# Expert stage: VectorE computes the remainders of all six weight pieces of an expert, GpSimd of none

## What was changed

The two remainders of an expert's down weights are computed by VectorE in the expert's first block, one ahead of that block's `y` and one behind it. GpSimd's loop body is left with the scatter alone.

```diff
@@ vector, phase_b
+        def rest_of_dn(e, slot, pieces):
+            for i in pieces:
+                dve.wait_ge(dn_hi, DN_PIECES * e + i + 1)
+                rest_of_piece(dve, dn_piece(slot, i), dn_split)
+
         def body(n, slot, e, j, has_next, in_first):
             if has_next[0]:
                 with in_first():
...
             times_up(n, 1)
             x_rest(n + 1)
             a_rest(0, 2 * n + 2)
+            with in_first():
+                rest_of_dn(e, slot, range(DN_PIECES // 2))
             y(n)
+            with in_first():
+                rest_of_dn(e, slot, range(DN_PIECES // 2, DN_PIECES))
@@ gpsimd, phase_b
         def body(n, slot, e, j, has_next, in_first):
-            with in_first():
-                for i in range(DN_PIECES):
-                    pool.wait_ge(dn_hi, DN_PIECES * e + i + 1)
-                    rest_of_piece(pool, dn_piece(slot, i), dn_split)
             scatter(n)
```

## What the kernel has to compute

```python
# x: (16, 128, 256), E, K, H, I = 8, 2, 256, 1024
x = x + tanh(g_xattn[0]) * xattn(layernorm(x), ctx, ctx, mask, ...)
h = layernorm(x)
bids = sigmoid(einsum('bsh,eh->bse', h, conf_w) + conf_b) * wealth
top_bids, selected = top_k(bids, 2)
combine = sum(one_hot(selected, 8) * softmax(top_bids)[..., None], axis=2)
def ffn(gw, uw, dw):                      # (1024,256), (1024,256), (256,1024)
    return (silu(h @ gw.T) * (h @ uw.T)) @ dw.T
x = x + tanh(g_ffn[0]) * einsum('ebsh,bse->bsh', vmap(ffn)(gate_w, up_w, down_w), combine)
```

## Baseline

| what | value |
|---|---|
| median of 3 runs | 555.74 us (555.51 to 556.62) |
| profiled execution, its own time | 556.19 us |
| its span in the trace | 554.5 us |
| TensorE matmul busy | 501.8 us, 90% |
| VectorE busy | 287.6 us, 52% |
| ScalarE busy | 249.2 us, 45% |
| GpSimd busy | 208.8 us, 38% |
| mean granted TensorE clock | 0.969 |

### Profiler output for the unedited kernel

One profiled execution on the slowest core, in us unless ns is written; L12 is line 12 of the kernel. 1 busy time (PEld: TensorE's weight loads), 2 busy tenths in 40 slices (PEclk: granted clock), 3 DMA queues, 4 the chain that ended last, 5 costly groups with the idle time before them and its releaser, 6 DMA issues.

```text
span 554.5 us, 12014 instructions
## 1 busy us (share of the span) xinstructions
PE 501.8 (90%) x3223; PEld 419.0 (76%) x3224; DVE 287.6 (52%) x708; ACT 249.2 (45%) x660; POOL 208.8 (38%) x238
## 2 busy tenths in 40 slices
PE   4999999999329998999999999989999999999990
PEld 3888888887217777788888888877888888888870
DVE  2768888877716848643333333387333434333330
ACT  1577767777227847532323323276332323232320
POOL 6323556533635757713131212258522121313121
PEclk9999999999759999999999999999999999999996
DMA  8662322111258967411112121553211121111211
GB/s 264 214 219 95 98 83 63 58 50 59 96 143 321 313 219 230 138 29 26 22 28 28 29 28 29 134 161 105 30 29 28 29 28 29 26 23 27 28 19 19
DMA packets 27004, 49.86 MB, mean 90 GB/s; under 512 B 3297, under 2 KB 23905, under 8 KB 24929
## 3 DMA queue, kind: packets, MB, share of 16 engines
q1 hardware_dynamic: 17968, 32.18, 17.5%
q0 software_dynamic: 7296, 9.47, 10.0%
q10 hardware_dynamic: 1712, 7.88, 4.4%
HBM read 36.76 MB, written 12.75 MB: 89 GB/s over the span
## 4 chain that ended last, share of the span: by engine, by line
PE 82%; issue 6%; DMA 3%; DVE 3%; POOL 2%; ACT 1%; SPq 0%; DVEq 0%; POOLq 0%; ACTq 0%
PE ps_g L1110 20%; PE ps_u L1110 19%; PE ps_y L1126 12%; PE ps_t L1116 5%; PE ps_y L1125 5%; PE bank L574 3%; PE bank L583 2%; PE bank L606 2%; PE bank L634 2%; PE bank L565 2%; PE ps_s L599 2%; POOL expert_rows L408 2%; PE ps_x L1100 1%; PE ps_s L591 1%; DMA w_rest_s<-in_w_rest 1%
## 5 line engine op out<-in xcount | busy, mean ns | idle before, releaser
L1263 DVE TENSOR_TENSOR act_s<-silu,ps_u 128x512 f32<-128x512 f32 x76 | 52.2, 687 | 176.7 <-ACT silu L1187 176.7
L1187 ACT ACTIVATE silu<-ps_g 128x512 f32<-128x512 f32 x76 | 45.4, 598 | 190.5 <-PE ps_u L1110 190.5
L1126 PE MATMUL ps_y<-w_dn,a_hi 128*128 (+1 forms) x312 | 117.8, 405 | 1.0 <-DVE y_ring L1274 1.0
L1327 POOL CAST ids<-meta 128x1 int32 x39 | 10.2, 261 | 200.5 <-DVE y_ring L1274 191.2
L1125 PE MATMUL ps_y<-w_dn,a_lo 128*128 (+1 forms) x273 | 79.7, 292 | 0.0
L1311 POOL DMA_INDIRECT out<-y_out,ids x40 | 64.4, 1609 | 30.7 <-POOL y_out L1328 30.4
L1110 PE MATMUL ps_g<-w_hi,x_hi 128*128 128x512 f32 x152 | 62.4, 411 | 7.9 <-DVE x_lo L1258 7.9
L1126 PEld LDWEIGHTS ps_y<-w_dn,a_hi 128*128 128x128 f32 x312 | 58.8, 189 | 9.7 <-DVE y_ring L1274 1.2
L1110 PE MATMUL ps_u<-w_hi,x_hi 128*128 128x512 f32 x152 | 60.8, 400 | 0.0
L1110 PE MATMUL ps_u<-w_lo,x_hi 128*128 128x512 f32 x152 | 60.7, 399 | 0.0
L1110 PE MATMUL ps_g<-w_hi,x_lo 128*128 128x512 f32 x152 | 60.6, 398 | 0.0
(11 more groups left out here) (155 smaller groups left out, 913.2 us busy)
## 6 DMA issues: line engine op xcount, KB each, us to landing
raw<-in_w_experts SPq DMA_DIRECT2D x8, 2048.0 KB, 8.6
raw<-in_w_experts ACTq DMA_DIRECT2D x7, 1024.0 KB, 5.1
xb<-expert_rows SPq DMA_DIRECT2D x39, 129.0 KB, 2.0
x_all<-in_x SPq DMA_DIRECT2D x16, 128.0 KB, 4.3
out<-x SPq DMA_DIRECT2D x16, 128.0 KB, 1.7
ctx_s<-in_ctx_t SPq DMA_DIRECT2D x15, 128.0 KB, 2.6
expert_rows<-pad_rows SPq DMA_DIRECT2D x8, 129.0 KB, 2.3
mask_s<-in_mask SPq DMA_DIRECT2D x8, 128.0 KB, 2.2
```

The costliest lines, as they stand in the source:

```text
L1126: ins = pe.matmul(ps_y2[:, :], a_hi[c][:, n, :], w, start=(k == 0), stop=(k == KI - 1))
L1187: act.activation(silu[c][:, :], ps_g[c][:, :], ACT.Silu).then_inc(silu_ok, 1)
L1263: dve.tensor_tensor(act_s[c][:, :], silu[c][:, :], ps_u[c][:, :], ALU.mult).then_inc(act_ok, 1)
```

## Measured

Faster: a run takes 0.94% less time than it did.

The kernel took 550.67 us (median of 4 runs, 550.33 to 552.48) against 555.62 us for the kernel before on the same chip: ratio 0.9906, 95% interval 0.9885 to 0.9928, so about 5 us or 0.9% faster. The forecast was 551.5 us.

The account below looks back on a forecast made before the run. TensorE was taken to bound the expert stage except at first blocks, where it waits for x_lo from a late VectorE; gains of 2.9 + 1.4 = 4.3 us led to a forecast of 551.5 us, range 549.8 to 554.8 us.

Parts of the forecast that it names:

- What bounds the stage: Expert stage: TensorE bounds it except at experts' first blocks, where it waits for x_lo, 7.9 us in eight waits.
- The copy held by GpSimd: VectorE's meta copy ahead of x_lo waits until GpSimd's down piece ends; without pieces there, 0.7 to 1.6 us each goes.
- The sum: Expert stage: gains of 0.7 us, two of about 1.1 us and four of 0.35 us, 2.9 + 1.4 = 4.3 us.
- VectorE's longer cycle: One-block expert followed at once by another: x_lo to x_lo goes from 10.75 to about 10.4 us, gaining 0.3 to 0.4.
- Its own terms: Cycle of 10.75 us: minus 1.2 copy, minus 1.09 and 0.31 idle, minus 0.25 first pieces, plus 2.4 added pieces.
- The two first blocks behind long experts: First blocks of two experts following long ones: gain about 1.1 us each, with TensorE itself becoming the limit.
- the stage's first block: First expert of the expert stage: gains 0.7 us.
- The down remainders come no later than before: Down pieces moved to VectorE are ready no later, since GpSimd needed 2.4 us for each.
- The way to the other side: Copy's delay has another cause and stays; four back-to-back experts lose about 0.8 us each, about 559 us; chance of slower 0.05.

## Looking back

### Why the prediction was right, and where it was not

**Main cause.** The kernel became 5 us faster because GpSimd no longer subtracts 128x1024 pieces while VectorE works on SBUF tiles. In the expert stage TensorE's waits for `x_lo` fell from 7.9 to 1.8 us. With the subtractions of the down weights left out on every engine the kernel took 549.08 us against 555.61 us; with GpSimd given such pieces again, on a tile of its own that nothing reads, the new kernel went from 550.67 to 573.33 us.

**What bounds the stage: right.** The prediction said that TensorE bounds it except in first blocks of experts, where it waits for `x_lo`. From `x_lo` to `x_lo` a usual block takes 9.52 us before and 9.53 us after; the seven blocks that end with those waits took 10.30 to 12.44 us and now take 9.89 to 11.91 us. (The eighth wait is the first of the stage.)

**The copy held by GpSimd: right as what had made `x_lo` late, too narrow as the cause.** The prediction read the slow copy of `meta` (up to 1.75 us in place of 0.16 us) as held until GpSimd's piece ends, and it now takes at most 0.40 us. VectorE's and GpSimd's timelines of before bear the reading out:

```profile
227.40 0.91 DVE L1256 COPY meta<-xb 128x2 f32 x1
```
```profile
225.53 2.76 POOL L116 TENSOR_TENSOR w_dn<-raw,w_dn 128x1024 fp32r<-128x1024 f32 x1 [0.36 <-ACT w_dn L112]
```

The copy ends at 228.31 us, GpSimd's piece at 228.29 us; in the two other blocks where that piece stands alone in the view, the copy ends 0.03 and 0.04 us behind it. But freeing the copy alone is worth nothing that could be measured: put behind `x_lo`, the kernel before took 555.29 us (ratio 0.9999, 0.9974 to 1.0023), and put on ScalarE 555.91 us (0.9988, 0.9961 to 1.0016). The early waits vanish, and then a 1.21 us piece of VectorE is held for 3.86 us. The sum worked because the change takes away the GpSimd pieces themselves, so that no long piece is left to pass the hold on.

This is what the Trainium skill, "SBUF — State Buffer", section "Who interferes with whom", states: a VectorE instruction with two SBUF inputs contends with a GpSimd instruction that reads SBUF, and the second to start is blocked until the first is done. This case's traces agree: the copy written as a two-input operation was held up to 1.746 us, and `x_lo`, with an input in PSUM, never was (0.41 to 0.43 us in all 39 blocks). The copy in its own form, with one input, was held as long, up to 1.751 us.

**VectorE's longer cycle: right in kind, a little too long.** For a one-block expert that follows at once the prediction put 10.4 us in place of 10.75 us. Its own terms (10.75 - 1.2 - 1.09 - 0.31 - 0.25 + 2.4) add up to 10.3 us, a gain of 0.45 and not of 0.35 us. It came out at 10.0 to 10.2 us, though two of the four such blocks began from 10.3 us and so gained only 0.3 us. The two first blocks behind long experts were put at a gain of 1.1 us each, where TensorE was said to become the limit, a limit that no row gave; they gave 1.5 us; the stage's first block was put at 0.7 us and gave 0.5 us. Together the first blocks gained 5.4 us where the sum had 4.3 us.

**"The down remainders come no later than before": wrong.** This is the step that failed. GpSimd needed 2.4 us for a piece but began at once; VectorE does the second one only behind `y`. In the second block of the third expert, counted from the end of `x_lo`, that piece was ready 2.0 us later before (199.32 against 197.31 us) and is ready 3.3 us later now (199.40 against 196.14 us), just when TensorE wants it. GpSimd's timeline of before and VectorE's of after:

```profile
193.74 5.58 POOL L116 TENSOR_TENSOR w_dn<-raw,w_dn 128x1024 fp32r<-128x1024 f32 x2 [2.20 <-ACT w_dn L112]
```
```profile
198.19 1.21 DVE L116 TENSOR_TENSOR w_dn<-raw,w_dn 128x1024 fp32r<-128x1024 f32 x1
```

TensorE's and its weight loads' timelines of after:

```profile
199.10 0.60 PE L1116 MATMUL ps_t<-ident,act_s 128*128 128x128 f32 x4
199.65 0.50 PE L1126 MATMUL ps_y<-w_dn,a_hi 128*128 x1
```
```profile
199.65 0.19 PEld L1126 LDWEIGHTS ps_y<-w_dn,a_hi 128*128 128x128 f32 x1 [0.18 <-issue]
```

and the same two operations in a usual block, here of before:

```profile
241.16 0.60 PE L1116 MATMUL ps_t<-ident,act_s 128*128 128x128 f32 x4
241.51 0.48 PE L1126 MATMUL ps_y<-w_dn,a_hi 128*128 x1
```

The first down product starts 0.55 us behind the transposes where 0.35 us is usual. Four blocks in which VectorE makes no other pieces grew so by 0.2 us each, from 9.55 to 9.75 us, and that is the 0.8 us taken back from the 5.4. In the four first blocks behind one-block experts the same start came 0.56 to 0.64 us behind the transposes, 0.35 us before; there it is hidden in the gain. The profile names no releaser for this wait; that it is the remainder is read from the times, and from the kernel without remainders, whose same four blocks take 9.53 to 9.55 us, and whose whole time is 1.6 us shorter. Between `x_lo` and `x_lo` over the stage the net gain is 372.7 - 368.2 = 4.5 us, close to the predicted 4.3 us by two errors of opposite sign, which is luck.

**The way to the other side: its time was far too mild.** The prediction's rival left the hold in place with VectorE's extra pieces added, at 559 us. The kernel nearest to that, the new one with GpSimd given as many pieces as before, took 573.33 us: the hold falls on the pieces as well as on the copy, and after its long waits TensorE ran three blocks at a mean granted clock of 0.77 to 0.85.

### What to carry to other kernels

Where a tiny VectorE operation takes many times its usual time, look at what GpSimd does at that moment; and where both engines work on SBUF tiles alone, do not count GpSimd as a second engine: moving 16 pieces from it to VectorE added 19 us of work there and saved 5 us of the whole. Moving the one victim away does not help as long as the long GpSimd instructions stay, since the next operation takes its place. After such a move, check not only how late the bound engine's first input is but when each moved result is ready against when it is wanted.

### What the runs showed of the hardware that was not expected

**VectorE's pieces, back to back, kept GpSimd out until the last.** In after, a GpSimd cast of 128x1 (0.18 us as a rule) started while VectorE ran pieces back to back from 188.19 us to about 191.6 us, and ended only with the last of them; the indirect transfer behind it was then slow to be issued, too (1.56 us as a rule). Both happened three times, with 3.20 to 3.21 and 3.74 to 3.75 us:

```profile
188.51 3.21 POOL L1336 CAST ids<-meta 128x1 int32 x1 [5.36 <-DVE y_ring L1274]
...
192.83 3.74 POOL L1320 DMA_INDIRECT out<-y_out,ids  x1 [0.78 <-POOL y_out L1337]
```

The other way round, the held copy of VectorE got in between two GpSimd pieces (it took 1.36 us while GpSimd ran two pieces in 5.56 us). The scatter is behind nothing that TensorE waits for, so this costs nothing here.

**A long wait can cost TensorE more than its length.** After waits of 3.1 and 3.5 us (GpSimd kept busy beside the new kernel) the mean granted clock of the next block was 0.85, between 1.0 (2.4 GHz) and the lower level of 0.5 (1.2 GHz), and that block took 11.3 us while TensorE was 99% busy; after a wait of 3.4 us they were 0.77 and 11.9 us. A wait of 2.53 us was followed by 0.85 and 11.01 us in the kernel before with the copy behind `x_lo` (0.50 from 382.5 to 384.5 us), and one of 2.5 us by 1.00 and 9.46 us in the kernel before with the copy on ScalarE. The blocks behind the kernel before's waits of up to 1.7 us were at 1.00, except the first of the stage: 0.80, behind 13.4 us in which TensorE was busy for 0.66 us.
